# The last shared group's down product in float32 from unsplit values

## The edit

The last group's four hidden products are kept whole in float32, in buffers of expert inputs that are free by then. Its down product is one float32 pass with the raw weights instead of three passes with the parts. The raw weights are loaded a second time, when the eleventh expert tile's input is read, into a buffer of the attention that is free by then. `hs_rest(n0 + 7)` now stands ahead of the first product of the last group. `SJ` is 4, `SG` 2, `NG` 8, `XS_RING` 10.

```diff
+        wso_raw = probs[:, :, :].rearrange("p a m -> p (a m)")[:, 0:SJ * D].rearrange("p (j d) -> p j d", j=SJ)
+        hp_last = xs[:, 0:SJ, 0:ST]
...
                 load(t, ahead.pop(0))
+                if t == XS_RING:
+                    sp.dma_start(wso_raw, w_shared_out.rearrange("(j p) n -> p j n", p=P)).then_inc(S["wso_in"], 16)
...
+            def shared_out_last():
+                pe.wait_ge(S["wso_in"], 16)
+                pe.wait_ge(S["hp_set"], NG * SJ)
+                for t in range(SG):
+                    n = (NG - 1) * SG + t
+                    for j in range(SJ):
+                        last = mm(out_bank(n)[:, 0:D], hp_last[:, j, t * P:(t + 1) * P], wso_raw[:, j, :],
+                                  start=(j == 0), stop=(j == SJ - 1))
+                    last.then_inc(S["down_in_ps"], 1)
...
-            shared_out(NG - 1)
+            shared_out_last()
...
-            for n in range(NG_FIRST * SJ + 1, NG * SJ):
+            n_last = (NG - 1) * SJ
+            for n in range(NG_FIRST * SJ + 1, n_last + 1):
                 shared_next(n)
-            hs_high(NG * SJ - 1)
+            for n in range(n_last + 1, NG * SJ):
+                shared_silu(n)
...
+            def hs_product_last(j):
+                n = (NG - 1) * SJ + j
+                dve.wait_ge(S["silu_set"], n + 1)
+                if j == 0:
+                    dve.wait_ge(S["xst_in_ps"], ET)
+                    dve.wait_ge(S["kept"], ET)
+                v.tensor_tensor(hp_last[:, j, :], sg[:, n % 2, :], shared_bank(n)[:, ST:2 * ST], ALU.mult).then_inc(S["hp_set"], 1)
...
-            shared_h(n0 + 8)
+            hs_rest(n0 + 7)
+            hs_product_last(0)
             add_choices(1)
-            shared_h(n0 + 9)
-            shared_h(n0 + 10)
-            shared_h(n0 + 11)
-            hs_rest(n0 + 11)
+            hs_product_last(1)
+            hs_product_last(2)
+            hs_product_last(3)
             add_choices(2)
             add_choices(3)
```

More of the change, by code:

```diff
@@ L250, in build @@
             pos_set tgate_set counted pads_known padded experts_set stamped bo_cleared
-            ws_high_set ws_split x2t_low_set shared_in_ps silu_set hp_set hs_high_set hs_set down_in_ps shared_added
+            ws_high_set ws_split x2t_low_set wso_in shared_in_ps silu_set hp_set hs_high_set hs_set down_in_ps shared_added
             xst_in_ps xst_set gu_in_ps esg_set eh_set eht_in_ps eht_set y_in_ps ys_set kept
```

## The program it belongs to

```python
xt = layernorm(x).reshape(-1, 256)                      # 2048 tokens
y = sum over the two chosen experts of score * expert(xt)
shared = silu(xt @ Ws_gate.T) * (xt @ Ws_up.T) @ Ws_down.T   # hidden width 512
y = y + sigmoid(xt @ Wsg.T) * shared
out = x + y
```

## Baseline

| | before |
|---|---|
| time, median of 3 (lowest, highest) | 268.33 us (267.28, 269.02) |
| profiled execution: time, span | 268.26 us, 265.7 us |
| PE (matmul) busy | 252.2 us, 95% |
| DVE (VectorE) busy | 158.6 us, 60% |
| ACT (ScalarE) busy | 130.5 us, 49% |
| POOL (GpSimd) busy | 143.1 us, 54% |
| chain that ended last | PE 82%, DVE 8%, DMA 3%, issue 2%, POOL 2%, ACT 1% |

### Its profile

The page is one execution under the profiler, slowest core; times in us unless marked ns, Lnnn a source line. Parts: engine busy times, 40 slices in busy tenths (PEclk is TensorE's granted clock), DMA queues, the critical chain, the costliest instruction groups (busy, mean ns, idle before and its releaser), DMA issues.

```text
span 265.7 us, 5693 instructions
## 1 busy us (share of the span) xinstructions
PE 252.2 (95%) x1681; PEld 229.1 (86%) x1681; DVE 158.6 (60%) x503; ACT 130.5 (49%) x343; POOL 143.1 (54%) x190
## 2 busy tenths in 40 slices
PE   8998999999999999789999989999999999999990
PEld 8887988997898987669999978888888888899990
DVE  0788488896766798348877523333333333345895
ACT  2634646565555645453323315666666666644320
POOL 8714389886564333877778604555555555540000
PEclk9999999999999999999999999999999999999997
DMA  6999990000000029993475535666665542226944
GB/s 236 353 375 382 335 168 3 2 0 0 0 2 0 1 66 351 320 342 122 124 212 187 199 94 142 184 188 200 190 189 164 165 135 80 81 78 220 398 175 158
DMA packets 29301, 43.99 MB, mean 166 GB/s; under 512 B 7084, under 2 KB 22137, under 8 KB 29017
## 3 DMA queue, kind: packets, MB, share of 16 engines
q1 hardware_dynamic: 23080, 26.25, 32.9%
q0 software_dynamic: 3792, 10.43, 10.7%
q10 hardware_dynamic: 2400, 6.97, 7.9%
HBM read 26.99 MB, written 18.77 MB: 172 GB/s over the span
## 4 chain that ended last, share of the span: by engine, by line
PE 82%; DVE 8%; DMA 3%; issue 2%; POOL 2%; ACT 1%; SPq 0%; DVEq 0%; POOLq 0%
PE quad L786 15%; PE quad L727 13%; PE result L593 12%; PE quad L572 8%; PE result L798 8%; PE result L741 7%; PE turned L780 4%; DMA attn_w<-in_wv 3%; PE turned L584 3%; PE turned L727 2%; PE quad L792 2%; DVE x_all L1404 1%; PE turned L560 1%; POOL tokens_by_expert L480 1%; PE quad L546 1%
## 5 line engine op out<-in xcount | busy, mean ns | idle before, releaser
L521 POOL DMA_INDIRECT results<-expert_bufs,keep x47 | 45.1, 960 | 41.4 <-ACT expert_bufs L1015 41.4
L786 PE MATMUL quad<-we_sb,expert_bufs 128*128 x188 | 48.5, 380 | 0.2 <-ACT expert_bufs L1002 0.2
L1379 DVE TENSOR_TENSOR expert_bufs<-expert_bufs,quad 128x128 f32<-128x128 f32 x47 | 13.5, 288 | 48.2 <-ACT expert_bufs L1008 48.2
L593 PE MATMUL result<-vo_sb,pt_sb 128*128 128x256 f32 (+1 forms) x160 | 37.7, 382 | 1.0 <-ACT pt_sb L896 0.8
L480 POOL DMA_INDIRECT tokens_by_expert<-rows,pos x32 | 32.1, 1004 | 10.5 <-issue 7.6
L786 PEld LDWEIGHTS quad<-we_sb,expert_bufs 128*128 128x128 f32 x188 | 32.0, 190 | 3.0 <-issue 0.4
L593 PEld LDWEIGHTS result<-vo_sb,pt_sb 128*128 128x128 f32 (+1 forms) x160 | 29.5, 190 | 5.8 <-ACT pt_sb L896 1.3
L727 PE MATMUL quad<-x2t_high,wsi_high 128*128 128x256 f32 x112 | 32.2, 287 | 0.0
L727 PE MATMUL quad<-x2t_high,wsi_low 128*128 128x256 f32 x112 | 31.6, 282 | 0.0
L727 PE MATMUL quad<-low,wsi_high 128*128 128x256 f32 x112 | 31.2, 279 | 0.0
L798 PE MATMUL result<-we_sb,expert_bufs 128*128 x94 | 28.0, 379 | 0.0
(11 more groups left out here) (204 smaller groups left out, 602.0 us busy)
## 6 DMA issues: line engine op xcount, KB each, us to landing
we_sb<-in_w_expert ACTq DMA_DIRECT2D x4, 1536.0 KB, 9.1
expert_bufs<-tokens_by_expert SPq DMA_DIRECT2D x47, 130.0 KB, 2.2
tokens_by_expert<-filler SPq DMA_DIRECT2D x1, 3968.0 KB, 22.2
tokens_by_expert<-tokens_by_expert SPq DMA_DIRECT2D x16, 130.0 KB
rows<-in_x_t SPq DMA_DIRECT2D x4, 512.0 KB, 12.0
rows<-results SPq DMA_DIRECT2D x4, 512.0 KB, 7.8
we_sb<-results SPq DMA_DIRECT2D x4, 512.0 KB, 8.5
x_all<-in_x SPq DMA_DIRECT2D x3, 512.0 KB, 13.4
```

The source lines that it names most:

```text
L521: pool.indirect_dma_start(results_dram, bass.IndirectOffsetOnAxis(keep[:, t, 0:1].bitcast(U32), 0), ys[:, t % YS_RING, :], None).then_inc( ...
L593: last = mm(result_x, pt_sb[0:KEYS[c], c, :], vo_sb[0:KEYS[c], t // TB, c, :], start=(c == 0), stop=(c == KC - 1))
L786: last = mm(quad[:, 0, t % 2, 0:2 * P], xst[:, t % 2, k, :], we_flat[:, bass.ds(off + k * 2 * P, 2 * P)], start=(k == 0), stop=(k == KD - 1))
L1379: v.tensor_tensor(eh[:, t % 2, :], esg[:, t % 2, :], quad[:, 0, t % 2, P:2 * P], ALU.mult).then_inc(S["eh_set"], 1)
```

## A guess before measuring

The prediction took VectorE to bound the end of the kernel. A saving of 1.80 us there, less 0.34 for the later second block, gave a net gain of about 1.46 us and a time of 266.9 us, range 266.0 to 268.1.

## Measured

Faster: a run takes 0.77% less time than it did.

| | before | after |
|---|---|---|
| time, median | 267.96 us (6 executions, 267.28 to 269.02) | 265.84 us (6 executions, 265.62 to 266.59) |
| ratio, 95% interval | | 0.9923 (0.9906 to 0.9939) |
| span, median | 265.7 us (79 executions, run beside the experiments) | 264.1 us (6 executions) |
| profiled execution: time, span | 268.26 us, 265.7 us | 265.62 us, 263.9 us |

The time of an execution is longer than its span by a part in which the profile shows no engine at work, and this part differs: 2.2 to 3.0 us in 61 of 91 executions of the kernel before, 1.7 to 2.1 in the other 30, and 1.7 in all six of the changed kernel. So the span, too, is compared from here on.

A forecast was written before the change was run, and what follows sets the result against it.

The forecast's parts named there:

- VectorE, not TensorE, sets the end: End of the kernel: VectorE was to set the time, with no gap from its three shared slices to the last addition.
- 0.7 us of slack: TensorE's float32 product was to end at about 259.9 us, the last addition to begin at 260.6.
- 3.5 was forecast: Last shared product on TensorE: eight float32 products, two records each about 0.22 us apart, 3.5 us from 256.20.
- The saving of 1.80 us in that stretch: VectorE between second and third block of additions: 3.00 us was to become 1.20 without four roundings and four subtractions.
- the forecast one: Third product's wait: its activation of 0.38 us can begin only when the first product, 0.42 us, has freed its buffer.
- The exchange that costs 0.34 us: First unsplit product behind the subtraction that waits for ScalarE: VectorE's second block of additions was to start 0.34 us later.
- The load is free: Second load of the weights, among the experts, whose inputs are read up to ten tiles ahead: expected to cost nothing.
- The feared delay of the scatters: Rival: 512 KB load delays expert-result scatters, ring four deep; TensorE stands some 2 us: 268.9 us; no separate chance given.
- The net of 1.46 us: Whole kernel: saving of 1.80 us on VectorE less 0.34 for the later second block, about 1.46 us gained.

## Looking back

### Why the prediction was right in its mechanism and too small in its sum

**What made the kernel faster.** The main cause is VectorE's stretch between its second and its third block of additions of expert results. Before, it held three products and four subtractions, and after each product VectorE had to wait for ScalarE to round it to its high part: 3.00 us. With the values left whole, three products remain: 1.26 us. VectorE sets the end from there on, in both kernels. With the roundings and subtractions put back as work that nothing reads, and the float32 product and the second load kept, the stretch took 3.01 us and the span was 265.7 us again, that of the kernel before; with the split left out, but the product in three passes and no second load, the stretch took 1.26 us and the time was 266.03 us, against 265.84 of the changed kernel.

**VectorE, not TensorE, sets the end: right.** The prediction left TensorE 0.7 us of slack before the last additions. Its float32 product took 3.62 us where 3.5 was forecast, from 255.80 to 259.42, and the last pair of additions began at 259.86 without waiting for it, 0.44 us later. With three quarters of this product left out, these additions began 24.36 us after the last expert product, against 24.37 with all of it. By the Trainium skill, "FP8 and Floating Point Precision", section "TensorE Precision Notes", true float32 takes four passes through the array; the trace agrees roughly, with 0.43 to 0.45 us for one float32 product of 256 columns against 0.12 for a pass of the rounded format.

**The saving of 1.80 us in that stretch: right.** It was 1.74. The wait was also the forecast one: the last activation can start only when the first product has freed its buffer, and it did start then (253.27, released by VectorE).

**The exchange that costs 0.34 us: right in place, with less behind it.** The change puts the preceding group's last subtraction ahead of the first whole product, and this moved the second block of additions by 0.30 us. But with the old order put back alone only 0.12 us reached the end, since the last activation then waited for the bank that TensorE fills, and the time was 265.81 us, against 265.84. This term is no loss that a reordering alone would win back.

**The load is free: right.** The kernel before with the load alone took 268.10 us, ratio 1.0004 (0.9985 to 1.0022), and its span stayed 265.7 us. The feared delay of the scatters, which write out the expert results, didn't come: the experts took 79.47 us before, 79.46 after and 79.47 with the load alone.

**The net of 1.46 us (1.80 less 0.34): right for the span, wrong for the time.** In the trace the last additions come 1.44 us earlier, counted from the last expert product; the median of the spans fell by 1.6 us. The step that failed is the last one, silent in the sum: the saving was taken off 268.33 us, a time that held more than the span, as if that rest would stay. With the span of 265.7 us, that time put 2.6 us beyond it. This part was 2.2 to 3.0 us in 61 of 91 executions of the kernel before, and 1.7 to 2.1 in the others; in all 62 executions of the changed kernel and of six variants it was 1.7 to 2.0. So of the 1.0 us by which the sum (266.87 us) was too high, 0.9 is this part, which fell from 2.6 to 1.7 us, and the rest the span. With 1.7 the sum would have been 265.7 - 1.46 + 1.7 = 265.9 us, against 265.84 measured. Some of the 0.9 lay in the starting time: 268.33 us was the median of three executions, and that of six was 267.96. From there 2.1 us were gained, about 1.6 in the span and about 0.5 in the part beyond it.

**What stays open.** Why the old kernel has the larger part, 2.2 us or more beyond its span, in two executions out of three. It isn't the missing load (with it alone, 8 of 12 executions had the larger part), nor TensorE's idle time at the end (7 us of it in the changed kernel: none of 6). The changed kernel with as many instructions more as it had lost on TensorE, ScalarE and VectorE, by the trace's count, had it in none of 6. Yet it is gone in all 12 executions of the old kernel with 24 more matmuls behind its last product, 267.38 us, and with the split kept and the product in float32, 267.42 us. In the two profiled executions with the larger part the fifteenth transfer of the first instruction queue came 1.7 us after the span's end. In the two profiles of the old program with the smaller part, with the load and with the 24 matmuls, it came inside the span; the changed kernel and its five variants, the lengthened one among them, made only fourteen. This goes together in all ten profiles; that it is the cause wasn't shown, nor what sets the moment of the fifteenth.

### What to carry to other kernels

An operand that is split into parts for a cheaper matmul has a price on other engines: here four subtractions on VectorE, which set the end, and four roundings on ScalarE that it waited for. Where TensorE has slack, float32 there removes them for 0.6 us more of TensorE's time (3.62 against 3.00). Here this was done for the last group alone; the other groups weren't tried. Set the sum on the span, and look at several executions to see what lies between the span and the time before the change is priced.

### What the runs showed of the hardware

In one and the same program the part beyond the span runs from 1.7 to 3.0 us, at 2.2 or more in 61 of 91 executions, and an edit off the critical path (24 matmuls at the end) removes the larger values: 0 of 12 executions. In ten profiles the larger part was there when a fifteenth transfer on the first instruction queue began after the span (267.4 us with a span of 265.7, and the like in a second profile), and not when it began inside (260.8 and 256.5) or was not made. The Trainium skill, "Runtime: NRT & Kernel Launch", section "Instruction fetch mechanics", says that the sequencer streams instructions in blocks of 16 KiB over its own DMA queue. The transfer of 0.02 MB on the instruction queue behind the span would fit such a block; no run here shows that anything waited for it.
